# Scores of 16 heads as two 64-row operand tiles instead of one 114-row tile with zero rows, on eight cores

**Profile.** One profiled execution on the slowest core, in us unless ns is written; L12 is line 12 of the kernel. 1 busy time (PEld: TensorE's weight loads), 2 busy tenths in 40 slices (PEclk: granted clock), 3 DMA queues, 4 the chain that ended last, 5 costly groups with the idle time before them and its releaser, 6 DMA issues.

```text
span 320.5 us, 5800 instructions; the slowest of 8 cores (315.5 to 320.5 us)
## 1 busy us (share of the span) xinstructions
PE 238.0 (74%) x2039; PEld 131.6 (41%) x2039; DVE 179.4 (56%) x477; ACT 156.8 (49%) x265; POOL 53.2 (17%) x122
## 2 busy tenths in 40 slices
PE   1414499999999755868999999989699877826335
PEld 1313265555555423632344444444243565504223
DVE  6894385666695363379667766357361444353331
ACT  2202046666668933210587787767567533402232
POOL 8950010000002021000200002013020300020100
PEclk9999999999999996575599999999969979965555
DMA  4049798000000226015000000301100000000000
GB/s 110 5 42 123 207 242 279 2 3 2 0 2 3 44 44 160 11 47 143 9 3 0 2 3 0 100 2 50 52 1 2 0 2 1 0 0 2 0 0 16
DMA packets 19938, 13.74 MB, mean 43 GB/s; under 512 B 4237, under 2 KB 19527, under 8 KB 19783
## 3 DMA queue, kind: packets, MB, share of 16 engines
q1 hardware_dynamic: 19287, 12.83, 16.7%
q10 hardware_dynamic: 624, 0.54, 0.7%
HBM read 8.83 MB, written 4.54 MB: 42 GB/s over the span
## 4 chain that ended last, share of the span: by engine, by line
PE 47%; DVE 18%; ACT 11%; DMA 10%; issue 9%; POOL 2%; SPq 2%; POOLq 0%; DVEq 0%; ACTq 0%
PE psum L771 8%; PE psum L801 8%; PE psum L733 5%; DVE mx L1260 5%; DVE parts L1340 4%; ACT E L1073 3%; ACT q_stack L1061 3%; DMA q_stack<-q_scratch 3%; PE psum L831 3%; DMA k_scratch<-parts 2%; PE psum L813 2%; PE psum L675 2%; PE psum L797 2%; PE psum L750 2%; PE psum L729 2%
## 5 line engine op out<-in xcount | busy, mean ns | idle before, releaser
L1260 DVE TENSOR_REDUCE mx<-psum 128x2 f32<-128x308 f32 (+5 forms) x176 | 93.9, 584 | 43.2 <-PE psum L729 11.2
L1073 ACT ACTIVATE E<-psum 128x1024 f32<-128x1024 f32 (+1 forms) x72 | 70.2, 977 | 30.6 <-PE psum L771 21.0
L1061 ACT COPY q_stack<-psum 2x512 bf16<-2x512 bf16 x48 | 27.5, 573 | 26.5 <-PE psum L750 25.7
L771 PE MATMUL psum<-q_stack,k_stack 114*128 114x256 bf16 (+1 forms) x224 | 36.0, 271 | 2.6 <-ACT E L1073 1.7
L733 PE MATMUL psum<-k_stack,q_stack 114*128 114x512 bf16 (+3 forms) x96 | 28.5, 335 | 8.6 <-DMA k_stack<-k_scratch 7.4
L801 PE MATMUL psum<-E,v_self 128*9 128x256 f32 (+1 forms) x448 | 33.2, 370 | 0.9 <-ACT acc_s L1081 0.5
L1491 POOL TENSOR_SCALAR nm<-mx 128x8 bf16<-128x8 f32 x24 | 5.8, 240 | 144.4 <-DVE mx L1260 90.9
L771 PEld LDWEIGHTS psum<-q_stack,k_stack 114*128 114x128 bf16 x224 | 20.4, 99 | 16.4 <-issue 4.8
L1020 ACT ACTIVATE fm<-psum,col 128x256 f32<-128x256 f32 x10 | 5.6, 564 | 32.2 <-PE psum L675 32.0
L729 PE MATMUL psum<-k_stack,q_stack 114*128 114x256 bf16 x64 | 16.1, 382 | 4.8 <-DVE mx L1260 2.3
L1479 POOL TENSOR_TENSOR rs<-ve,nhalf 128x2 f32<-128x2 f32 x17 | 12.2, 720 | 44.4 <-DVE ve L1214 44.3
(11 more groups left out here) (164 smaller groups left out, 392.8 us busy)
## 6 DMA issues: line engine op xcount, KB each, us to landing
q_stack<-q_scratch SPq DMA_DIRECT2D x12, 192.0 KB, 3.6
wset<-in_weights SPq DMA_DIRECT2D x1, 1664.0 KB, 15.9
k_stack<-k_scratch SPq DMA_DIRECT2D x8, 192.0 KB, 4.0
q_scratch<-parts SPq DMA_DIRECT2D x6, 192.0 KB, 2.6
bc<-in_bc SPq DMA_DIRECT2D x1, 960.0 KB, 12.2
wset<-in_weights SPq DMA_DIRECT2D x1, 832.0 KB, 9.1
q_scratch<-parts SPq DMA_DIRECT2D x6, 128.0 KB, 2.2
k_scratch<-parts SPq DMA_DIRECT2D x4, 192.0 KB, 2.9
```

Of the source, the lines that this page charges most:

```text
L771: mm = pe.matmul(ps[:, j * HT:j * HT + HT - q0], k, q, start=True, stop=not masked)
L1061: i = act.copy(q_stack[r:r + NEG, HALVES * a + hf, 4 * g + r // TILE_ROWS:4 * g + 4:2, :], ps.bitcast(BF16)[r:r + NEG, 0:2 * HT].rearrange ...
L1073: r = act.activation(e[:, :, 0:m], ps.rearrange("p (j t) -> p j t", j=4)[:, :, 0:m], ACT.Exp)
L1260: dve.tensor_reduce(o, src, AX.X, ALU.max).then_inc(frees(job), 1)
```

**Starting point.**

| what | value |
|---|---|
| median of 3 runs | 322.25 us (321.55 to 324.01) |
| profiled execution: span of the slowest core (its own time is not listed) | 320.5 us |
| spans of the eight cores | 315.5 to 320.5 us |
| TensorE, busy share and matmuls | 238.0 us, 74%, 2039 |
| VectorE, busy share | 179.4 us, 56% |
| ScalarE, busy share | 156.8 us, 49% |
| GpSimd, busy share | 53.2 us, 17% |
| chain that ended last | PE 47%, DVE 18%, ACT 11%, DMA 10%, issue 9% |

**Reference program.**

```python
# block 0, per sequence: x is 512 x 128, context is 154 x 128, H = 16, DH = 8
scores = einsum('bthd,bshd->bhts', q, concat(k_self, k_ctx)) * scale
scores = where((j >= t) | (j <= i), scores, -inf)
x = x + einsum('bhts,bshd->bthd', softmax(scores), v)
x = x + gelu(ln(ln(x)) @ w1 + b1) @ w2 + b2
# block 1: self attention, context attention, gated feed-forward, each with its residual
x = attention(ln1(x), ln1(x)) + x
x = attention(ln2(x), context) + x
x = geglu_ff(ln3(x)) + x
# blocks 2 and 3: attention with one head of 128 over tokens, context, context
```

**Modification.** Each head's q and k now take 50 rows at row 0 or row 64, and a score matmul names that row offset as its tile position; no zero rows are multiplied. The buffer of q has 8 pairs where it had 16 heads. In the ST job the four heads write PSUM and E in the order 0, 2, 1, 3, so that heads j and j+1 of a pair write different banks. The mask is added ahead of the scores, not behind them. The GpSimd memsets of q and k are gone; six DMAs write the two rows beside the terms from two small buffers. The durations in the scheduler are new, and with them the order of jobs (edits of the same kind, `mm(P, 2.5, False)` to `turned()`, are cut).

```diff
@@ -34,8 +34,7 @@
 TILE_ROWS = 64
 NEG = 2
 HR = NEG + KR
-STACK = TILE_ROWS + HR
-ONES = 1.0019378662109375
+E_AT = (0, 2, 1, 3)
 FC = 4
 EPS = 1e-5
 MASKED = -1.0e30
@@ -48,6 +47,7 @@
 K_RUNS = ((5, 1, 0, False), (3, 2, 0, False), (0, 3, 0, False))
 BOUNCED = 16 * len(Q_RUNS)
 STACKED = 16 * 2
+EDGES = 16 * 6
 SLOTS = 6
 
 
@@ -152,7 +152,8 @@
 ROTATING = ("R0", "R1", "R2")
 PAIRED = ("A", "B")
 SEM_HOP = 0.1
-DMA_TIME = 2.8
+DMA_TIME = 2.6
+STACK_TIME = 4.0
 
 
 def plan():
@@ -162,11 +163,18 @@
     jobs = {}
 
     def mm(n, count=1, fp32=True):
-        return ("PE", count * (0.02 + n / (800 if fp32 else 2200)))
+        return ("PE", count * (0.03 + n / (480 if fp32 else 1860)))
+
+    def turned(tiles=2):
+        return ("PE", 0.03 + 0.21 * tiles)
+
+    def mm_pair(n, count=1):
+
+        return ("PE", count * (0.03 + n / 3400))
 
     def act(n, count=1, columns=0):
 
-        return ("ACT", count * (0.06 + 0.095 * columns + n / 1215))
+        return ("ACT", count * (0.14 + 0.095 * columns + n / 1215))
 
     def dve(n, count=1):
         return ("DVE", count * (0.065 + n / 960))
@@ -195,8 +203,7 @@
         add(key, "R", [mm(n), act(n, 2 if key[:2] == ("q", CAUSAL) else 1), dve(n)], extra)
         add(("mid", *key), None, [dve_sb(n, 2), ("DVE", SEM_HOP), ("SP", 0.3)], [key], DMA_TIME)
         add(("stk", *key), None, [("SP", 0.2)],
-            [("mid", *key), ("qzero", HALVES * key[1] + key[2]) if key[0] == "q" else
-             ("ones", key[0], key[1] if key[0] == "k" else 0)], DMA_TIME)
+            [("mid", *key)], STACK_TIME)
         return ("stk", *key)
 
 
...
     add(("mask",), None, [dve(P)], [("load", "mask")])
     add(("v_ones",), None, [("DVE", 1.8)], [])
-    for key, time in ((("k", 0), 1.8), (("k", 1), 1.8), (("kc", 0), 1.1)):
-        add(("ones", *key), None, [("POOL", time)], [])
-    for i in range(3 * HALVES):
-        add(("qzero", i), None, [("POOL", 1.8)], [])
+    add(("edges",), None, [("SP", 1.2)], [], DMA_TIME)
     add(("col",), "R", [mm(P, 1, False), act(36), pool(4, 4)], [("load", "rows")])
...
-        add(("turn", 0, hf), "R" if hf else "ACC", [mm(P, 2.5, False), act(HT)], [n, ("col",)])
+        add(("turn", 0, hf), "R" if hf else "ACC", [turned(), act(HT)], [n, ("col",)])
         for what in "qk":
             split((what, CAUSAL, hf), HT, [("turn", 0, hf), ("load", "w0")])
         add(("v", CAUSAL, hf), "R", [mm(P, 2), dve(HT)], [("turn", 0, hf), ("load", "bc0"), ("v_ones",)])
...
@@ -312,7 +316,7 @@
                 need += [("stk", "k", a, h) for h in ([u[1]] if u[2] == "half" else range(HALVES))]
             n = {"both": (u[1] + 1) * P + S, "ctx": 2 * S, "half": T,
                  "self": T if a == SELF else (u[1] + TPH + 1) * P}[u[2]]
-            add(key, "R", [mm(n * 1.05, 1, False), dve(n)], need)
+            add(key, "R", [mm_pair(n), dve(n)], need)
             units.append(key)
         add(("nm", c), "R", ([dve(8)] if joined(c) else []) + [("POOL", 0.57 + 2 * SEM_HOP), ("PE", 0.5), act(2 * HT, 2)], units)
         before = ("ST", c - 1, key_tiles(c - 1)[-1]) if c else None
@@ -320,7 +324,7 @@
         for i, kt in enumerate(key_tiles(c)):
             n = HT - first_query(c, kt)
             columns = n if kt == "B" else 4 * n
-            add(("ST", c, kt), "AB", [mm(n + P / 2 * diagonal(c, kt), 4, False), act(columns)], [("nm", c), before,
+            add(("ST", c, kt), "AB", [mm_pair(n + P * diagonal(c, kt), 4), act(columns)], [("nm", c), before,
                 ("PV", *steps[steps.index((c, kt)) - SLOTS]) if steps.index((c, kt)) >= SLOTS else None])
             before = ("ST", c, kt)
             add(("PV", c, kt), "ACC" if i == 0 else None, [mm(n, 4, False)],
...
@@ -437,7 +441,7 @@
         ctx_a = sb("ctx_a", [P, D])
         ctx_b = sb("ctx_b", [SB, D])
         ctx_t = sb("ctx_t", [P, S])
-        q_stack = sb("q_stack", [P, 3 * HALVES, H, HT], BF16)
+        q_stack = sb("q_stack", [P, 3 * HALVES, PAIRS, HT], BF16)
         k_stack = sb("k_stack", [P, 2, PAIRS, T], BF16)
         kc_stack = sb("kc_stack", [P, 2, PAIRS, S], BF16)
         v_self = sb("v_self", [P, 2, NT, H, DH + 1])
...
@@ -708,8 +714,12 @@
             a, hf, g = round_of(c)
             h = 4 * g + j
 
-            q = q_stack[0:STACK, HALVES * a + hf, h, :]
-            k = k_stack[0:STACK, min(a, 1), h // 2, :]
+            r = TILE_ROWS * (h % 2)
+            rows_of = slice(r, r + HR)
+            q = q_stack[rows_of, HALVES * a + hf, h // 2, :]
+            k = k_stack[rows_of, min(a, 1), h // 2, :]
+            kc = kc_stack[rows_of, min(a, 1), h // 2, :]
+            pe.wait_ge(edges_laid, EDGES)
             pe.wait_ge(stacked[op_no[("q", a, hf)]], STACKED)
             if a != CROSS and what != "ctx":
                 for b in ([i] if what == "half" else range(hf + 1) if a == CAUSAL else range(HALVES)):
@@ -718,24 +728,27 @@
                 pe.wait_ge(stacked[op_no[("kc", min(a, 1))]], STACKED)
             if a == CAUSAL:
                 pe.wait_ge(mask_ready, 1)
-            kc = kc_stack[0:STACK, min(a, 1), h // 2, :]
             ps = claim(pe, job)
             if what == "ctx":
                 for t in range(TPH):
                     mm = pe.matmul(ps[:, t * S:(t + 1) * S], q[:, t * P:(t + 1) * P], kc,
-                                   start=True, stop=True)
+                                   start=True, stop=True, tile_position=(r, 0))
             elif what == "half":
                 for t in range(TPH):
                     mm = pe.matmul(ps[:, t * HT:(t + 1) * HT], q[:, t * P:(t + 1) * P],
-                                   k[:, cols(i)], start=True, stop=True)
+                                   k[:, cols(i)], start=True, stop=True, tile_position=(r, 0))
             else:
+
                 m = T if a == SELF else (TPH * hf + i + 1) * P
-                mm = pe.matmul(ps[:, 0:m], q[:, i * P:(i + 1) * P], k[:, 0:m],
-                               start=True, stop=(a == SELF))
-                if a == CAUSAL:
-                    mm = pe.matmul(ps[:, m - P:m], identb[:, :], maskb[:, :], start=False, stop=True)
+                masked = a == CAUSAL
+                if masked:
+                    pe.matmul(ps[:, m - P:m], identb[:, :], maskb[:, :], start=True, stop=False,
+                              skip_group_check=True)
+                mm = pe.matmul(ps[:, 0:m], q[:, i * P:(i + 1) * P], k[:, 0:m], start=not masked, stop=True,
+                               tile_position=(r, 0), skip_group_check=True)
                 if what == "both":
-                    mm = pe.matmul(ps[:, m:m + S], q[:, i * P:(i + 1) * P], kc, start=True, stop=True)
+                    mm = pe.matmul(ps[:, m:m + S], q[:, i * P:(i + 1) * P], kc, start=False, stop=True,
+                                   tile_position=(r, 0), skip_group_check=True)
             mm.then_inc(fills(job), 1)
 
         def pe_turn_max(pe, job):
@@ -759,18 +772,31 @@
             await_taken(pe, ("nm", c))
             ps = claim(pe, job)
             q0 = first_query(c, kt)
+            n = HT - q0
+            i = HALVES * a + hf
+            if kt == "B":
+                for j in range(4):
+                    h = 4 * g + j
+                    r = TILE_ROWS * (h % 2)
+                    mm = pe.matmul(ps[KB * j:KB * j + KB, 0:HT], kc_stack[r:r + HR, l, h // 2, S - KB:S],
+                                   q_stack[r:r + HR, i, h // 2, :], start=True, stop=True,
+                                   tile_position=(r, KB * j), skip_group_check=True)
+                mm.then_inc(fills(job), 1)
+                return
             masked = diagonal(c, kt)
+            if masked:
+                for j in range(4):
+                    o = E_AT[j] * HT
+                    pe.matmul(ps[:, o:o + P], maskb[:, :], identb[:, :], start=j < 2, stop=False,
+                              skip_group_check=True)
             for j in range(4):
                 h = 4 * g + j
-                q = q_stack[0:STACK, HALVES * a + hf, h, q0:HT]
-                if kt == "B":
-                    mm = pe.matmul(ps[KB * j:KB * j + KB, 0:HT], kc_stack[0:STACK, l, h // 2, S - KB:S], q,
-                                   start=True, stop=True, tile_position=(0, KB * j), skip_group_check=True)
-                    continue
-                k = kc_stack[0:STACK, l, h // 2, 0:P] if kt == "A" else k_stack[0:STACK, a, h // 2, kt * P:(kt + 1) * P]
-                mm = pe.matmul(ps[:, j * HT:j * HT + HT - q0], k, q, start=True, stop=not masked)
-                if masked:
-                    mm = pe.matmul(ps[:, j * HT:j * HT + P], maskb[:, :], identb[:, :], start=False, stop=True)
+                r = TILE_ROWS * (h % 2)
+                k = (kc_stack[r:r + HR, l, h // 2, 0:P] if kt == "A" else
+                     k_stack[r:r + HR, a, h // 2, kt * P:(kt + 1) * P])
+                o = E_AT[j] * HT
+                mm = pe.matmul(ps[:, o:o + n], k, q_stack[r:r + HR, i, h // 2, q0:HT], start=not masked, stop=True,
```

(72 more changed lines are left out.)

**Outcome.** Run time went up by 5.6%.

The changed kernel is slower: 345.58 us median of four runs (340.51 to 352.20) against 321.90 us of the kernel before in the same comparison, a ratio of 1.0556 (95% interval 1.0499 to 1.0612). Two of its four runs, 350.5 and 352.2 us, in which one or two cores fell some 20 us behind the others, are left out of the ratio; the two others took 340.51 and 340.65 us, and the profiled execution is the 340.65 us one.

What follows compares the result with a forecast made beforehand. The prediction took TensorE as the limit in the attention rounds, with a cast held up by memsets at the start. From 322 us it took 7 for the start and 13 for the rounds: 302 us, range 287 to 317.

Steps and rivals of the forecast that it cites:

- a start 7 us earlier: At the start: without GpSimd memsets the 10.26 us VectorE cast falls below 1 us; 7 us of the 9 gained.
- the 13 us off the attention rounds: Attention rounds: of 24 us less TensorE work on ST and S, about 13 us reach the end.
- The strongest counter-case of the prediction: Attention rounds: TensorE idles, granted clock falls to 0.50, new job order adds waits; about 326 us; slower by over 1%: 0.05.
- The term for ST: ST matmuls, four in 0.61 us: a third off, 0.2 us for each of 72 full-key-tile steps, 14 us.
- The 10 us off S: S matmuls: some 10 us off, with neighbouring jobs sharing the array only when the order puts them next to each other.
- the next limit: Self-attention rounds: ScalarE, at 19.5 of 24 us, limits next after TensorE; in the causal rounds VectorE does.

**Why the prediction was wrong.**

The forecast was 302 us (287 to 317); the time was 340.6 us in the runs compared, 1.0556 times that of before. The sum was a start 7 us earlier and 13 us less of TensorE's work in the attention rounds, and nothing against them.

The start was right, in its cause and nearly in its size. Without the GpSimd memsets the VectorE cast that had taken 10.26 us took 0.23, and the first scores came at 29.1 to 31.3 us on the eight cores instead of 36.2 to 37.6, between 5 and 8 us earlier.

The step that failed is the 13 us off the attention rounds: it took a score matmul on half of the rows to cost less, and never more, and put the changes between these matmuls and full-array ones at nothing. The main cause of the slowdown is that the causal mask stayed a full-array matmul among scores on 64-row tiles. Each change between the two left 0.10 us in which nothing starts (from a mask to its scores 0.16 us at the full clock, 0.06 before), and there are two such changes at nearly every causal unit, where TensorE was the limit. The causal part, from the first scores to the end of the eighth and last causal round, took 97.2 us on the average of the eight cores, where it had taken 79.7. With the mask matmuls moved to 64-row tiles, and with as many matmuls in the same order, it took 82.4 us, and the kernel 320.7 us instead of 340.6. That kernel leaves half of the mask out, and matmuls of neighbouring heads can run side by side in it, which for the masks of ST gives some 2 of the 20 us, an estimate from their durations. The Trainium skill, "TensorEngine Tiling (Array Packing)", section "Tiling Modes", says that changing the tiling mode, and not just the tile, drains TensorE; the trace agrees, with 95 to 109 ns over the columns of the matmul ahead. The kernel before had paid this only around the weighted values, and the prediction did not ask what else would alternate with the tiles.

The second part is the clock, and it is not apart from the first: the kernel with the masks on the tiles also had its clock back sooner. The strongest counter-case of the prediction had the clock (it falls, the new order adds waits, 326 us), with TensorE idle as its reason. The profile shows hardly any idle time, 18.00 of 18.00 us busy on a core at 0.50, but it counts the gaps at the changes as busy. Before, the clock rose 3.4 to 6.4 us after the first scores; in the changed kernel 24 to 53 us after them, and the core with the latest rise ended last (82.5 us and 338.9 us, against 53.9 and 327.4). With 250 full-array matmuls right up to the first scores, the clock was at 1.00 when they began, and fell 3 to 6 us later. With the masks on the tiles, in either order of jobs, it still rose only 18 to 24 us after the first scores. There a core did 47 matmuls in its first 6.4 us, as a core did before, with the same columns; before, on 114 and 128 rows, the clock then rose, and on 50 and 64 rows it stayed at 0.50 through 129 matmuls more. That points to the rows in use, but no run changes them alone. The Trainium skill, "TensorE: Matmul & The Clock Gate", section "Part 1: The HAM clock gate", ties the clock to how busy TensorE has been. The clock here did not follow the busy time of the profile, which was 6.33 of these 6.40 us ahead of the rise before, and 6.24 of 6.40 us without a rise on half of the rows.

The third is the order of jobs, which the sum priced at nothing and the counter-case at a few waits: with the old durations in the scheduler the changed kernel took 330.1 us, so the new ones cost 10 us; which of them, and through which wait, wasn't tried. With the mask in its tile as well the kernel took 311.7 us.

What tiling should bring was half right. The term for ST, the shifted scores with keys on the partitions, had the right size where its matmuls follow each other: four take 0.39 us instead of 0.61, 0.22 us a step where 0.2 was forecast. The 10 us off S, the scores for the row maximum, did not come at all in the causal rounds of the changed kernel, since a unit is one head, on one row tile, and the mask came in between. And little of it reached the end: in the kernel with the masks on the tiles and the old order, TensorE at the full clock needed 47.6 us from the first to the eighth causal round against 49.4 before on the same core, and the slower first round, at the half clock, gave back 2.2 us. So most of the 10 us by which this kernel is ahead of the kernel before is its start, 7.9 us earlier on the average of the eight cores.

In the self-attention rounds the new order took what tiling gave. From the first to the last of the eight rounds core 3 needed 42.5 us before and after, but 40.5 us with the old order. The forecast named ScalarE as the next limit there; ScalarE (the fourth engine) was busy for 33 to 34 us of each of these stretches and the rounds could still become shorter, so its work alone did not set their time. Core 3 before, in a stretch of 43 us:

```profile
171.00:214.00 43.00, 40.41 (x408) 18.77 (x400) 25.36 (x64) 33.46 (x46) 4.80 (x17) 1.00 0.07 20
```

after:

```profile
183.00:226.00 43.00, 38.56 (x426) 14.32 (x422) 25.01 (x65) 34.35 (x47) 5.24 (x19) 0.98 0.08 20
```

and with the old order, the same 408 matmuls as before in 40.5 us:

```profile
174.70:215.20 40.50, 36.53 (x408) 14.03 (x400) 24.84 (x61) 32.71 (x46) 4.80 (x17) 1.00 0.08 21
```

The sum, on core 3, where the span grew from 316.4 to 330.6 us: first scores 5.7 us earlier, causal part 15.2 us longer (13 of them the full-array masks and the clock that is late with them, 2 the order), the rest 4.7 us longer. The slowest core adds 4.2 us to this, as it lies 8.3 us behind core 3 with its late clock, where it lay 4.1 us behind before.

**What to carry to other kernels.**

Before putting matmuls on row tiles, list what else TensorE does between them: one full-array matmul in each unit can cost more than tiling wins. Moving that matmul onto the tile took the cost away here, in a kernel that leaves half of the mask out; a second mask matmul for the other half, or gathering the masks, was not tried. Look at the granted clock of the new work, and not only at its busy time, and at each core, since the slowest one sets the time. Change a scheduler's durations apart from its operands, so that the two can be told apart.

**What the runs showed of the hardware that was not expected.**

A TensorE that the profile shows as busy did not hold the clock: on 64-row tiles with full-array masks between them it fell to 0.50 3 to 6 us after the first scores and stayed there for 17 to 44 us, at 4.91 busy of 5.00 us before the fall, gaps at the changes of tiling counted in. Without such changes, the same 47 matmuls in 6.4 us that had brought the clock up on 114 and 128 rows did not on 50 and 64. A time of the rise that differs by 29 us between two cores with the same work went with a causal part that ended 10.2 us later and a span 11.5 us longer. And one VectorE cast took 10.26 us, waiting through several GpSimd memsets that followed each other.
